# A causal attention stage: negated scores, joint operations on the two chunks of a row, another bank rotation and one pair loop

## What was changed

The query weights are scaled by -1/sqrt(HD), so scores arrive negated, the maximum becomes a minimum, and the exponential takes `scale=-1`. The masked minimum runs over the whole last chunk of a row, with a mask 512 wide, and takes the minimum of the first chunk as its start value. Where the two chunks of a row lie in neighbouring banks, one exponential covers both; the same holds for copy and subtraction, but for rows 7 of both heads. Row 15 of a pair has banks 4 and 0 and stays split throughout. The rotation of the banks starts at chunk 3 (counted from 0). The nested loops over batches and pairs become one loop over 31 pairs and the last pair apart.

```diff
+def together(s):
+    work = chunks(s)
+    if len(work) == 2 and score_bank(work[1][0]) == score_bank(work[0][0]) + 1:
+        return [(2, work[0][0], 0, CH + work[1][2])]
+    return [(1, *one) for one in work]
+
+def turned(s):
+    return [(1, *one) for one in chunks(s)] if s % NT == NT - 1 else together(s)
+
+RING_START = 3
 def score_bank(ci):
-    return ci % SBANKS
+    return (ci - RING_START) % NCHUNK % SBANKS
 def bank_before(ci):
-    if ci >= SBANKS:
-        return ci - SBANKS
-    return max(c for c in range(NCHUNK) if score_bank(c) == score_bank(ci)) - NCHUNK
+    return max(c for c in range(-NCHUNK, ci) if score_bank(c) == score_bank(ci))
...
-            with eng.Fori(0, B - 1) as b:
-                with eng.Fori(0, PAIRS - 1) as p:
-                    body(b * PAIRS + p, b, "middle")
-                body(b * PAIRS + PAIRS - 1, b, "last")
-            with eng.Fori(0, PAIRS - 1) as p:
-                body((B - 1) * PAIRS + p, B - 1, "middle")
+            with eng.Fori(0, NPAIR - 1) as n:
+                body(n, n // PAIRS, "middle")
             body(NPAIR - 1, B - 1, "final")
...
-                for ci, c, k in chunks(s):
-                    act.activation(probs[:, s % 2, CH * c:CH * c + k], ps_s[:, score_bank(ci), 0:k], ACT.Exp,
-                                   bias=neg_max[:, s % 4:s % 4 + 1],
-                                   accum_out=den[:, h, i, c:c + 1]).then_inc(exp_done, 1)
+                for count, ci, c, k in together(s):
+                    act.activation(probs[:, s % 2, CH * c:CH * c + k], banks_from(score_bank(ci), k), ACT.Exp,
+                                   bias=neg_max[:, s % 4:s % 4 + 1], scale=-1.0,
+                                   accum_out=den[:, h, i, c:c + 1]).then_inc(exp_done, count)
...
-            def pt_high(n, s, ci, c, k):
+            def pt_high(n, s, count, ci, c, k):
                 i = s % NT
-                act.wait_ge(p_turned, NCHUNK * n + ci + 1 + P_TURNED_CREDIT)
+                act.wait_ge(p_turned, NCHUNK * n + ci + count + P_TURNED_CREDIT)
...
-                    for ci, c, k in chunks(s):
-                        pt_high(n, s, ci, c, k)
+                    for work in turned(s):
+                        pt_high(n, s, *work)
...
                 ci, c, k = chunks(s)[which]
-                at = which
                 dve.wait_ge(scored, NCHUNK * n + ci + 1)
-                if c == i // 4:
-                    own = ps_s[:, score_bank(ci), k - P:k]
-                    dve.tensor_tensor_reduce(own, own, msk[:, :], 1.0, -3e38, ALU.add, ALU.max,
-                                             part_max[:, s % 2, at:at + 1]).then_inc(part_done, 1)
-                    at += 1
-                    k -= P
-                if k:
-                    dve.tensor_reduce(part_max[:, s % 2, at:at + 1], ps_s[:, score_bank(ci), 0:k], AX.X, ALU.max)\
-                       .then_inc(part_done, 1)
-                    at += 1
-                if c == i // 4:
-                    dve.wait_ge(part_done, parts[STEPS] * n + parts[s] + at)
-                    dve.tensor_reduce(neg_max[:, s % 4:s % 4 + 1], part_max[:, s % 2, 0:at], AX.X, ALU.max,
-                                      negate=True).then_inc(max_done, 1)
+                own = ps_s[:, score_bank(ci), 0:k]
+                if which < len(chunks(s)) - 1:
+                    dve.tensor_reduce(neg_part[:, s % 2:s % 2 + 1], own, AX.X, ALU.min).then_inc(part_done, 1)
+                    return
+                smallest = 3e38
+                if which:
+                    dve.wait_ge(part_done, NT * n + parts[s])
+                    smallest = neg_part[:, s % 2:s % 2 + 1]
+                dve.tensor_tensor_reduce(own, own, msk[:, CH - k:CH], 1.0, smallest, ALU.add, ALU.min,
+                                         neg_max[:, s % 4:s % 4 + 1]).then_inc(max_done, 1)
...
-            def pt_low(n, s, ci, c, k):
+            def pt_low(n, s, count, ci, c, k):
...
-                dve.wait_ge(pt_hi_done, NCHUNK * n + ci + 1)
-                dve.tensor_tensor(pt_lo[i // 4][:, at[0], at[1]], ps_s[:, score_bank(ci), 0:k].rearrange("p (j q) -> p j q", q=P),
-                                  f(pt_hi[i // 4][:, at[0], at[1]]), ALU.subtract).then_inc(pt_lo_done, 1)
+                dve.wait_ge(pt_hi_done, NCHUNK * n + ci + count)
+                dve.tensor_tensor(pt_lo[i // 4][:, at[0], at[1]], banks_from(score_bank(ci), k).rearrange("p (j q) -> p j q", q=P),
+                                  f(pt_hi[i // 4][:, at[0], at[1]]), ALU.subtract).then_inc(pt_lo_done, count)
...
-                if c:
-                    dve.tensor_tensor(den_sum[:, h, blocks], den[:, h, blocks, 0], den[:, h, blocks, 1],
-                                      ALU.add).then_inc(den_summed, 1)
+                if r == 3:
+                    dve.tensor_reduce(den_sum[:, :], den[:, h, blocks, :], AX.X, ALU.add).then_inc(den_summed, 1)
...
-                        if kind == "q" and idx in (0, 2) and kind_of_body == "last":
-                            pe.wait_ge(xt_in[idx // 2], 32 * b + 64)
+                        if kind == "q" and idx in (0, 2):
+                            pe.wait_ge(xt_in[idx // 2], 32 * ((n + 1) // PAIRS) + 32)
```

More of the change, by code:

```diff
@@ L736, in attention_stage @@
         cs = sb("cs", [P, 4, 2, 256])
-        msk = sb("msk", [P, P])
+        msk = sb("msk", [P, CH])
         idn = sb("idn", [P, P])
@@ L753, in attention_stage @@
         ctx_lo = sb("ctx_lo", [P, CH], F32R)
-        part_max = sb("part_max", [P, 2, 4])
+        neg_part = sb("neg_part", [P, 2])
         neg_max = sb("neg_max", [P, 4])
         den = sb("den", [P, 2, NT, 2])
-        den_sum = sb("den_sum", [P, 2, NT])
+        den_sum = sb("den_sum", [P, 4])
         rden = sb("rden", [P, 2, NT])
@@ L799, in attention_stage, with banks_from @@
         dve_own = signal("dve_own")
+        def banks_from(first, k):
+            return ps_s[:, :, :].rearrange("p b n -> p (b n)")[:, CH * first:CH * first + k]
         def batches(eng, body):
-            with eng.Fori(0, B - 1) as b:
-                with eng.Fori(0, PAIRS - 1) as p:
-                    body(b * PAIRS + p, b, "middle")
-                body(b * PAIRS + PAIRS - 1, b, "last")
-            with eng.Fori(0, PAIRS - 1) as p:
-                body((B - 1) * PAIRS + p, B - 1, "middle")
+            with eng.Fori(0, NPAIR - 1) as n:
+                body(n, n // PAIRS, "middle")
             body(NPAIR - 1, B - 1, "final")
@@ L1031, in exps @@
                 h, i = divmod(s, NT)
-                for ci, c, k in chunks(s):
-                    act.activation(probs[:, s % 2, CH * c:CH * c + k], ps_s[:, score_bank(ci), 0:k], ACT.Exp,
-                                   bias=neg_max[:, s % 4:s % 4 + 1],
-                                   accum_out=den[:, h, i, c:c + 1]).then_inc(exp_done, 1)
-            def pt_high(n, s, ci, c, k):
+                for count, ci, c, k in together(s):
[3 more added lines that the diff above has]
+            def pt_high(n, s, count, ci, c, k):
                 i = s % NT
-                act.wait_ge(p_turned, NCHUNK * n + ci + 1 + P_TURNED_CREDIT)
+                act.wait_ge(p_turned, NCHUNK * n + ci + count + P_TURNED_CREDIT)
                 act.activation(pt_hi[i // 4][:, 4 * c:4 * c + k // P, P * (i % 4):P * (i % 4) + P],
-                               ps_s[:, score_bank(ci), 0:k].rearrange("p (j q) -> p j q", q=P), ACT.Copy).then_inc(pt_hi_done, 1)
+                               banks_from(score_bank(ci), k).rearrange("p (j q) -> p j q", q=P), ACT.Copy).then_inc(pt_hi_done, count)
             def ctx_high(n, k):
@@ L1112, in scale_q @@
                 dve.wait_ge(raw_in["q"], 16 * (m + 1))
-                dve.tensor_scalar(raw["q"][:, :, :], raw["q"][:, :, :], float(1.0 / np.sqrt(HD)), None,
+                dve.tensor_scalar(raw["q"][:, :, :], raw["q"][:, :, :], float(-1.0 / np.sqrt(HD)), None,
                                   ALU.mult).then_inc(q_scaled, 1)
@@ L1125, in products @@
                 dve.tensor_tensor(prod_b[:, idx % 2], pair, cs[:, t, ::-1], ALU.mult).then_inc(prod_done, 1)
[L1127 to L1130, removed]
+            parts = [sum(len(chunks(r)) - 1 for r in range(s + 1)) for s in range(STEPS)]
             def part_maxima(n, s, which):
-                i = s % NT
                 ci, c, k = chunks(s)[which]
-                at = which
@@ L1137, in part_maxima @@
                 dve.wait_ge(scored, NCHUNK * n + ci + 1)
-                if c == i // 4:
-                    dve.sem_inc(dve_own, 1)
-                    own = ps_s[:, score_bank(ci), k - P:k]
-                    dve.tensor_tensor_reduce(own, own, msk[:, :], 1.0, -3e38, ALU.add, ALU.max,
-                                             part_max[:, s % 2, at:at + 1]).then_inc(part_done, 1)
-                    at += 1
-                    k -= P
-                if k:
```

(29 more changed lines are left out.)

## The computation

```python
x = x + 0.5 * ffn(layernorm(x))           # 4 experts, 256 wide
x = x + attn(layernorm(x))
x = x + 0.5 * ffn(layernorm(x))

def attn(x):                              # H = 16 heads, HD = 128
    q, k, v = split_heads(x @ Wq), split_heads(x @ Wk), split_heads(x @ Wv)
    q, k = rope(q), rope(k)
    scores = einsum('bhqd,bhkd->bhqk', q, k) / sqrt(HD)
    scores = where(causal, -1e30, scores)
    ctx = einsum('bhqk,bhkd->bhqd', softmax(scores), v)
    return merge_heads(ctx) @ Wo
```

## Baseline

| | |
|---|---|
| median of 3 runs | 2207.69 us (2207.21 to 2208.29) |
| profiled execution's own time | 2208.11 us |
| its span in the profile | 2206.3 us |
| mean granted TensorE clock | 0.981 of full speed |
| TensorE busy | 2055.1 us, 93% |
| VectorE busy | 1769.6 us, 80%, 4804 instructions |
| ScalarE busy | 1326.5 us, 60%, 3239 instructions |
| GpSimd busy | 1101.0 us, 50% |
| TensorE busy between 250 and 1000 us (attention) | 724.88 of 750 us, clock 1.00 |

### One profiled run, no edit

The page is one execution under the profiler, slowest core; times in us unless marked ns, Lnnn a source line. Parts: engine busy times, 40 slices in busy tenths (PEclk is TensorE's granted clock), DMA queues, the critical chain, the costliest instruction groups (busy, mean ns, idle before and its releaser), DMA issues. The chain is left out here.

```text
span 2206.3 us, 49472 instructions
## 1 busy us (share of the span) xinstructions
PE 2055.1 (93%) x14448; PEld 1907.7 (86%) x14448; DVE 1769.6 (80%) x4804; ACT 1326.5 (60%) x3239; POOL 1101.0 (50%) x1080
## 2 busy tenths in 40 slices
PE   6859999999999999999999999999999999999868
PEld 6848888988889898888988899898889988898768
DVE  7867888888878888888878888888888888888666
ACT  5725666666656666666656666666666666666544
POOL 4435555455445555555445445555555455445133
PEclk9979999999999999999999999999999999999979
DMA  5562111111213111111212111111221111111054
GB/s 186 193 222 73 41 43 40 43 48 35 80 50 87 48 46 45 40 43 38 84 44 74 48 48 48 48 47 44 80 75 47 44 48 35 41 48 48 10 187 149
DMA packets 107735, 148.41 MB, mean 67 GB/s; under 512 B 10752, under 2 KB 71936, under 8 KB 106752
## 3 DMA queue, kind: packets, MB, share of 16 engines
q1 hardware_dynamic: 104768, 136.88, 21.9%
q10 hardware_dynamic: 2880, 10.49, 1.4%
HBM read 76.02 MB, written 20.97 MB: 44 GB/s over the span
## 5 line engine op out<-in xcount | busy, mean ns | idle before, releaser
L1033 ACT ACTIVATE probs<-ps_s,neg_max 128x512 f32<-128x512 f32 (+3 forms) x768 | 442.5, 585 | 336.9 <-DVE neg_max L1153 336.8
L965 POOL TENSOR_TENSOR qk_lo<-qk_raw,qk_hi 128x512 fp32r<-128x512 f32 x256 | 327.1, 1290 | 509.9 <-ACT qk_hi L1017 509.9
L1040 ACT ACTIVATE pt_hi<-ps_s 128x512 fp32r<-128x512 f32 (+3 forms) x768 | 348.1, 490 | 299.4 <-PE ps_s L1315 299.2
L1160 DVE TENSOR_TENSOR pt_lo<-ps_s,pt_hi 128x512 fp32r<-128x512 f32 (+3 forms) x768 | 403.0, 553 | 146.4 <-ACT pt_hi L1040 140.1
L1315 PE MATMUL ps_s<-idn,probs 128*128 128x128 f32 x2304 | 338.8, 274 | 3.3 <-ACT probs L1033 3.0
L1147 DVE TENSOR_REDUCE part_max<-ps_s 128x1 f32<-128x512 f32 (+3 forms) x640 | 333.9, 522 | 0.1
L1307 PE MATMUL ps_s<-qk_hi 128*128 128x512 f32 (+3 forms) x768 | 287.3, 374 | 39.4 <-DVE pt_lo L1160 38.4
L1326 PE MATMUL ps_c<-pt_hi,v_hi 128*128 128x512 f32 (+3 forms) x776 | 272.5, 351 | 23.7 <-DVE pt_lo L1160 23.7
L1315 PEld LDWEIGHTS ps_s<-idn,probs 128*128 128x128 f32 x2304 | 266.3, 140 | 18.0 <-ACT probs L1033 5.1
L1326 PE MATMUL ps_c<-pt_lo,v_hi 128*128 128x512 f32 (+3 forms) x776 | 269.0, 347 | 0.0
L1326 PE MATMUL ps_c<-pt_hi,v_lo 128*128 128x512 f32 (+3 forms) x776 | 268.8, 346 | 0.0
(11 more groups left out here) (120 smaller groups left out, 5736.3 us busy)
## 6 DMA issues: line engine op xcount, KB each, us to landing
qk_raw<-rot SPq DMA_DIRECT2D x256, 128.0 KB, 2.3
qk_raw<-qk_raw SPq DMA_DIRECT2D x128, 128.0 KB, 2.2
raw_q<-in_L_attn_Wq_dram SPq DMA_DIRECT2D x34, 256.0 KB, 2.5
raw_k<-in_L_attn_Wk_dram SPq DMA_DIRECT2D x34, 256.0 KB, 2.5
raw_v<-in_L_attn_Wv_dram SPq DMA_DIRECT2D x33, 256.0 KB, 2.6
raw_o<-in_L_attn_Wo_dram SPq DMA_DIRECT2D x32, 256.0 KB, 2.7
x<-x SPq DMA_DIRECT2D x16, 512.0 KB, 3.8
ffn_x_in<-in_L_attn_x_dram ACTq DMA_DIRECT2D x10, 512.0 KB, 4.5
```

The source lines that it names most:

```text
L965: pool.tensor_tensor(qk_lo[:, kind, h, toks], qk_raw[:, kind, h, toks], f(qk_hi[:, kind, h, toks]), ALU.subtract).then_inc(qk_lo_done, 1)
L1033: act.activation(probs[:, s % 2, CH * c:CH * c + k], ps_s[:, score_bank(ci), 0:k], ACT.Exp, bias=neg_max[:, s % 4:s % 4 + 1], accum_out=de ...
L1040: act.activation(pt_hi[i // 4][:, 4 * c:4 * c + k // P, P * (i % 4):P * (i % 4) + P], ps_s[:, score_bank(ci), 0:k].rearrange("p (j q) -> p ...
L1160: dve.tensor_tensor(pt_lo[i // 4][:, at[0], at[1]], ps_s[:, score_bank(ci), 0:k].rearrange("p (j q) -> p j q", q=P), f(pt_hi[i // 4][:, at ...
```

## Forecast, written ahead of the run

The prediction took TensorE to bound the kernel where the change acts. A gain of 34 us less 12 us, with two 4 us terms offsetting each other, made 22 us, so 2186 us, range 2162 to 2208.

## Measured

| | before | changed |
|---|---|---|
| median | 2207.45 us (2205.10 to 2208.29, 4 runs) | 2248.33 us (2243.65 to 2250.17, 4 runs) |
| span of the profiled execution | 2206.3 us | 2246.1 us |
| mean granted TensorE clock | 0.981 | 0.964 |
| VectorE busy | 1769.6 us | 1636.2 us |
| ScalarE busy | 1326.5 us | 1262.1 us |

A forecast was written before the change was run, and what follows sets the result against it.

The forecast's parts named there:

- TensorE bounds the attention: Attention stage: TensorE runs at full clock, waiting only 35.2 us on scores and 19.9 us on context; shortening VectorE or ScalarE returns no more.
- the new ring: Before the scores of a pair's first row: a long-free bank removes a 1.1 us wait in 31 pairs, 34 us gained.
- the term for row 7: Row 6's joint copy and subtraction lose their overlap, so row 7 starts 0.4 us later in 31 pairs, 12 us back.
- The sum: Whole kernel: 34 us gained less 12 us lost, 22 us faster, so 2186 us.
- The strongest way to the other side: Joint work delays second score chunks of rows 7, 15 and row 8: 62 us lost against 34, 2236 us; slower 0.11.
- the two small terms of 4 us each: Two more register waits per pair on TensorE may cost 4 us; the simpler loop may return 4 us.

## Afterwards

### Why the prediction was wrong

The forecast was 2186 us, 22 us less than before; measured were 2248 us. The main cause is one idle stretch of TensorE in each pair, ahead of the context matmuls of row 8, the first row of the second head, which need the subtraction of row 7. It grew from 0.69 to 1.95 us, which gave back all that the change gained elsewhere, and TensorE's granted clock fell to half behind it, which cost about 41 us more: with this idle stretch filled by repeated transposes and otherwise unchanged, the kernel took 2207.4 us. With copy and subtraction of row 6 split again, and nothing else undone, it took 2159.9 us.

- **Right: TensorE bounds the attention, and less work elsewhere returns nothing by itself.** VectorE's busy time fell by 133 us and ScalarE's by 64 us, and the time rose.
- **Right: the new ring takes away the scores' wait, counted as 34 us.** The idle time ahead of the score matmuls fell from 39.4 to 4.7 us, and the kernel before with the new ring alone was 37 us faster. Of the 31 waits that were counted, 29 were of the kind meant, 1.08 us each; the other two, 1.97 and 1.76 us, stood ahead of the scores of a pair's second row, at 651 and 1134 us.
- **Mis-sized: the term for row 7, "0.4 us later", 12 us back.** Row 6 was to have one copy and one subtraction in place of two each, and row 7 to start 0.4 us later for it. For these instructions alone that holds: the subtraction of row 6 ended 0.71 us later, and 0.35 us were saved behind it. But 0.71 us was enough for the scaling of the query weights, which had finished just ahead of GpSimd's subtraction `qk_lo`, to start 0.2 us behind it, and it took 1357 ns in place of 417. The row 7 subtraction ended 1.30 us later, counted from row 6's first transpose (0.71 and 0.94, less the 0.35), and the idle time at row 8 rose by 39.3 us in the whole kernel. With the scaling moved to step 4 this wait was 0.68 us again, and the kernel took 2194.7 us. The prediction read how long VectorE had been busy in this stretch, but not what GpSimd did beside it. The Trainium skill, page "SBUF — State Buffer", section "Who interferes with whom", says that a VectorE `tensor_scalar` on SBUF can need a port pair that GpSimd uses too, and that whichever starts first holds it for its whole instruction while the other is blocked. The traces agree: started 0.2 us behind GpSimd's instruction, the scaling ended 0.28 us after it; started 0.18 us ahead, as with row 6 split again, it took 0.42 us, and GpSimd's 1.37 in place of 1.29.
- **Missing: what the longer wait does to the clock.** The sum priced a wait at its own length and put the clock at nothing. Behind an idle stretch of 1.95 us the granted clock was 0.50 for more than 3 us, after 26 of 29 such waits, and TensorE's busy time for the same matmuls rose by 38.8 us; filling the stretch gave about 41 us back. The trace of the kernel before already held one such case: behind its one wait of 1.97 us the granted clock was 0.50 as well. The Trainium skill, page "TensorE: Matmul & The Clock Gate", section "HAM oscillation — how this bites in real kernels", describes a loop whose waits bring TensorE to half rate in each pass and prices it at half of the time spent at that rate. The trace agrees in kind: the clock fell once in nearly every pair.
- **The strongest way to the other side named the wrong places.** It had the second score chunks of rows 7 and 15 wait for the joint subtractions. All waits ahead of scores together were 4.7 us. Of its three places only row 8 was one, with 1.26 us more where it allowed 0.8 us.
- **Not settled:** the two small terms of 4 us each, which the prediction set against each other (register waits on TensorE, the simpler loop). No run shows either alone. With row 6 split, the kernel is 10 us faster than the kernel before with the new ring alone; the two profiled executions are 17.4 us apart. Of these 17.4 us, 11 stand in the row 8 waits (9.3 against 20.5 us between 250 and 2000 us) and 6.7 in two waits that probably belong to the turn of the loop over batches and are gone with the one loop. So the simpler loop may have returned its term; what the register waits cost can't be told from this.

### What to carry to other kernels

Before two instructions are joined, follow their result to the next wait of the bounding engine, and on that way look at each instruction's neighbours on other engines: here a shift of 0.7 us was enough to swap the order of two instructions that shut each other out, and a net delay of 0.36 us became one of 1.30. Fewer instructions on an engine that is not the bottleneck are worth only what they take off a wait, and a joint copy and subtraction lose the overlap of their halves. A wait of the matmul engine may cost more than its length, so when its busy time grows with the same matmuls, look at the granted clock right behind its longest waits.

### What the runs showed of the hardware

- An idle stretch of 1.95 us in a stream that is else without gaps was followed by the half clock after 26 of 29 such stretches; in the kernel before, waits of about 1.1 and 0.7 us in each pair and a single one of 1.76 us left the clock at 1.00, and the one of 1.97 us did not.
- A tiny instruction can be held as long as a large one. The sum of denominators, 128x4 elements and two SBUF inputs, had a median of 1056 ns and a minimum of 152 ns in the kernel before; one at 1047.71 us ended at 1048.95, GpSimd's `qk_lo` beside it ran from 1047.65 to 1048.93. Of the 64, the 62 that began while a `qk_lo` ran took over 1.0 us each, the other two 152 and 154 ns. As a reduction with one input it takes 151 ns in the changed kernel, where 31 of 32 began while a `qk_lo` ran (one at 1033.67 us, beside a `qk_lo` from 1033.40).
